# A ripple-attention block with FFN: head by head from a resident input, instead of token tile by token tile

## Chip, cores and metric

One Trainium2 chip, all 8 cores. Each core computes one of the 8 sequences, 4096 tokens of 1024 channels, with the same program; nothing passes between cores. The metric is the device time in microseconds of the slowest core.

## What is computed

The reference, cut to what matters (S = 4096, C = 1024, 8 heads of 128):

```python
xn = layernorm(x)                                   # per token
q, k, v = split(xn @ Wqkv)                          # heads of 128
offsets = [0, 1, 2, 4, ..., 4096]                   # pos = t - offset, valid where >= 0
tele = softmax(q . k[pos] / sqrt(128)) @ v[pos]     # 14 keys a query
conv = causal depthwise convolution of v, 7 taps
fq, fk = elu(q) + 1, elu(k) + 1
low  = fq @ (fk^T v) / (fq . sum(fk) + 1e-6)
attn = xn + (tele + conv + low) @ Wo
xp   = xn shifted by one token
r, kk = sigmoid(mix(xn, xp, mu_r) @ W_r.T), mix(xn, xp, mu_k) @ W_k.T
ffn  = r * (relu(kk)^2 @ W_v.T)
y    = x + attn + ffn
```

The linear part needs the sum over all tokens of fk^T v before its first use.

## The kernel before

All matmuls are in bf16. A projection group is 8 matmuls of 128x512 that add up in one PSUM bank. The kernel has two phases.

Phase one runs over 8 stages of 512 tokens. `load_x` brings x tiles of 128 tokens on the SP queue into a ring of three (a_x); ScalarE sums and squares, GpSimd takes the power, VectorE normalises, TensorE transposes to a_xf. Then come 24 projection groups (V, K, Q for each head; `tensor_prog`, L494), evacuated by ScalarE. VectorE computes the convolution (`conv`, L850, products in `tap`, L828) and elu of K (`fk`), TensorE transposes v and fk and adds up fk^T v. q, k, v, conv and xn are stored to memory by GpSimd (`pool_prog`). The whole Wqkv is loaded first, as three transfers with a cast from f32 to bf16 in GpSimd's queue (L350 to L352).

Phase two runs over 32 tiles of 128 queries for all heads at once. `scores` makes the scores of the diagonal and preceding key tile (L535) and of the far tiles 2, 4, 8 and 16 back (L540), each far one a full 128x128 product of which only the diagonal is used; `exps` (L750) and `masks` keep what is wanted, `weighted` (L558) multiplies by v. `low` and `h_tiles` follow, then the groups K, R, V, W of the FFN and of Wo (`dense`, L614). Their order is written out by hand in PLACES, 32 places a stage, and `ring_users` gives each user one of three PSUM banks. K, V and q tiles are reloaded by SP (`load_tile`, `load_q`), the convolution by `load_cv`. Every engine runs its own list in order, with semaphores between them, so a wait holds up all that stands behind it on its engine.

Touched lines that the steps use: L350 to L352 and L418, L421 (weights), L647, L648, L818 (normalisation), L828, L850 (convolution), L872 (difference of tokens for the FFN mix), L695 (projection copy), L728 (copy of 387 columns), L750, L756 (exps), L940 (mask), L983 (low), L988 (elu), L1006 (gate), L1016 (adding Wo), L1027 (sum of parts), L614 (dense).

## Time and profile before

| | us |
|---|---|
| median of 3 runs | 1228.2 (1222.93 to 1229.67) |
| span of the profiled execution, slowest core | 1230.0 |
| spans of the 8 cores in it | 1186.0 to 1230.0 |
| TensorE busy | 1039.8 (85%) |
| VectorE busy | 888.3 (72%) |
| ScalarE busy | 645.2 (52%) |
| GpSimd busy | 159.7 (13%) |
| moved by DMA | 180.53 MB, 147 GB/s on average |

The profile is of one execution on core 6. Busy times are unions over an engine's instructions; matmuls are pipelined, so the mean length of one is longer than the distance between two.

### The profile page before, as it was taken

Reading aid. Unit: us, or ns where it says so; the run is one execution under the profiler, and the core shown is the slowest. Engines: PE = TensorE matmul, PEld = TensorE weight load, DVE = VectorE, ACT = ScalarE, POOL = GpSimd, SP = SyncE. Lnnn points to the kernel's source line nnn. Section 1 sums busy time; section 2 is a strip of 40 time slices with the busy share of each in tenths; the row PEclk is TensorE's granted clock in tenths of the full one; section 3 lists DMA queues with packets and bytes.
Section 4 is the critical chain, followed back from the end, with each engine's and each line's share of the span. In section 5 each row is a group of like instructions: output and inputs, shape, how many; then the busy total and the mean of one; then the engine's idle time right before and its main releaser. Section 6 shows DMA issues by size and latency. Waiting matters only on the chain.

```text
span 1230.0 us, 24458 instructions; the slowest of 8 cores (1186.0 to 1230.0 us)
## 1 busy us (share of the span) xinstructions
PE 1039.8 (85%) x7557; PEld 600.2 (49%) x7696; DVE 888.3 (72%) x1721; ACT 645.2 (52%) x1044; POOL 159.7 (13%) x180
## 2 busy tenths in 40 slices
...
GB/s 165 187 95 187 165 160 179 130 155 120 121 122 159 65 184 137 210 174 82 125 147 141 119 171 138 143 176 113 210 161 112 248 131 131 239 113 177 134 112 35
DMA packets 80747, 180.53 MB, mean 147 GB/s; under 512 B 7792, under 2 KB 24176, under 8 KB 80624
## 3 DMA queue, kind: packets, MB, share of 16 engines
...
q14 instruction: 55, 0.45, 0.1%
...
## 4 chain that ended last, share of the span: by engine, by line
PE 46%; DMA 18%; DVE 17%; issue 11%; ACT 5%; SPq 1%; DVEq 1%; another core or an unknown queue 0%; ACTq 0%; POOL 0%; POOLq 0%
PE PS L614 18%; PE PS L494 17%; DMA a_x<-x 8%; DMA b_XS<-xn_sp 7%; PE PS L558 3%; DVE b_xr L893 2%; ACT b_e L750 2%; PE PS L475 2%; DMA s_mask<-mask_t 2%; PE PS L540 2%; DVE b_x L1016 2%; PE PS L458 1%; PE PS L535 1%; DVE b_r L1006 1%; DVE b_e L933 1%
## 5 line engine op out<-in xcount | busy, mean ns | idle before, releaser
L494 PE MATMUL PS<-a_xf,a_wq 128*128 128x512 bf16 x1489 | 344.1, 381 | 5.6 <-ACT a_xf L652 1.4
L750 ACT ACTIVATE b_e<-PS,s_con 128x512 bf16<-128x512 f32 (+1 forms) x368 | 219.7, 632 | 190.0 <-PE PS L540 156.1
L494 PEld LDWEIGHTS PS<-a_xf,a_wq 128*128 128x128 bf16 x1536 | 147.5, 99 | 164.9 <-issue 7.5
L614 PE MATMUL PS<-s_wv,b_ka 128*128 128x512 bf16 x487 | 120.7, 389 | 44.0 <-DVE b_r L1006 37.1
L614 PE MATMUL PS<-b_xk,s_wk 128*128 128x512 bf16 x493 | 116.5, 379 | 16.9 <-DVE b_x L1016 13.1
L614 PE MATMUL PS<-b_wo,b_hf 128*128 128x512 bf16 x490 | 119.6, 387 | 10.4 <-DVE b_hf L1037 9.8
L614 PE MATMUL PS<-s_wr,b_xr 128*128 128x512 bf16 x486 | 117.3, 382 | 4.8 <-DVE b_x L1016 2.0
L850 DVE TENSOR_TENSOR a_cv<-a_cv,a_tmp 128x2048 bf16<-128x2048 bf16 x96 | 117.0, 1219 | 3.1 <-DVE a_cv L850 3.1
L828 DVE TENSOR_SCALAR a_tmp<-a_vh,s_cw 128x512 bf16<-128x512 bf16 x384 | 110.3, 354 | 6.1
L558 PE MATMUL PS<-b_vc,b_e 128*128 128x129 bf16 x1288 | 95.0, 221 | 2.5 <-DVE b_e L940 2.4
L805 DVE TENSOR_SCALAR s_mean<-s_sum 128x2 f32<-128x2 f32 x16 | 3.1, 192 | 128.8 <-ACT a_junk L648 128.8
L438 POOL DMA_DIRECT2D y<-b_x x32 | 18.1, 565 | 579.3 <-DVE b_x L1016 532.8
L614 PEld LDWEIGHTS PS<-s_wv,b_ka 128*128 128x128 bf16 x512 | 47.7, 99 | 92.8 <-issue 49.4
L540 PEld LDWEIGHTS PS<-b_q,b_kc 128*128 128x128 bf16 x784 | 63.3, 98 | 55.1 <-issue 0.7
L721 ACT ACTIVATE b_ka<-PS 128x512 bf16<-128x512 f32 x64 | 38.2, 597 | 89.0 <-PE PS L614 88.9
L540 PE MATMUL PS<-b_q,b_kc 128*128 128x128 bf16 x784 | 82.9, 219 | 0.9
L933 DVE TENSOR_TENSOR b_e<-b_e,s_mask 128x1536 uint16<-128x1536 uint16 x64 | 70.4, 1101 | 17.8 <-ACT b_e L750 17.5
L768 ACT ACTIVATE b_r<-PS 128x512 f32<-128x512 f32 x64 | 38.3, 598 | 83.2 <-PE PS L614 61.5
L425 POOL TENSOR_TENSOR b_ka<-b_ka 128x512 bf16<-128x512 bf16 x64 | 75.0, 1176 | 47.5 <-ACT b_ka L721 47.2
L558 PEld LDWEIGHTS PS<-b_vc,b_e 128*128 128x128 bf16 x1288 | 78.6, 98 | 2.8 <-issue 2.6
L614 PEld LDWEIGHTS PS<-b_xk,s_wk 128*128 128x128 bf16 x512 | 47.0, 97 | 65.4 <-issue 18.0
L614 PEld LDWEIGHTS PS<-b_wo,b_hf 128*128 128x128 bf16 x512 | 47.7, 99 | 61.4 <-issue 17.0
...
## 6 DMA issues: line engine op xcount, KB each, us to landing
...
b_kc<-k_sp SPq DMA_DIRECT2D x72, 256.0 KB, 3.7
a_x<-x SPq DMA_DIRECT2D x32, 512.0 KB, 10.5
b_x<-x SPq DMA_DIRECT2D x32, 512.0 KB, 5.7
y<-b_x POOLq DMA_DIRECT2D x32, 512.0 KB, 2.9
v_sp<-a_vt POOLq DMA_DIRECT2D x8, 1032.0 KB, 7.1
xn_sp<-a_xf POOLq DMA_DIRECT2D x8, 1024.0 KB, 17.7
k_sp<-a_k POOLq DMA_DIRECT2D x8, 1024.0 KB, 9.0
```

The source lines that it names most:

```text
L425: e.tensor_tensor(b_ka[:, b, :], b_ka[:, b, :], b_ka[:, b, :], ALU.mult).then_inc(SM["po_ka"], 1)
L475: last = e.matmul(bank(5 + h // 3, 129 * (h % 3), 129 * (h % 3) + 129), a_fkt[:, j, h, :], a_vt[:, j, h, :], start=(st == 0 and h % 3 == 0 ...
L494: last = e.matmul(bank(n % 3), a_wq[:, kc, 128 * m:128 * (m + 1)], a_xf[st % 2][:, kc, :], start=(kc == 0), stop=(kc == 7), skip_group_che ...
L540: last = e.matmul(bank(b, 128 * i, 128 * i + 128), b_kc[:, far_slot(r, FAR[i]), h, :], b_q[:, r % 4, h, :], start=True, stop=True, skip_gr ...
L558: last = e.matmul(out, b_e[:, u % 3, c:c + 128], b_vc[:, slot, h, :], start=(i == 0), stop=(i == len(cols) - 1), skip_group_check=True)
L614: last = e.matmul(bank(n % 3), lhs, rhs, start=(kc == 0), stop=(kc == 7), skip_group_check=True)
L721: e.activation(b_ka[:, b, :], bank(n % 3), AF.Relu, scale=float(np.sqrt(0.5))).then_inc(SM["ac_k"], 1)
L750: e.activation(dst, src, AF.Exp, bias=s_con[:, 0:1], scale=SCL).then_inc(SM["ac_e"], 1)
L768: e.activation(b_r[:, 512 * d[2]:512 * d[2] + 512], bank(n % 3), AF.Tanh, scale=0.5).then_inc(SM["ac_r"], 1)
L828: inst = e.tensor_scalar(out[:, :, i, :], src, s_cw[:, h, j:j + 1], None, ALU.mult)
L850: inst = e.tensor_tensor(acc, acc, a_tmp[:, j % 2], ALU.add)
L933: e.tensor_tensor(eb, eb, s_mask[:], ALU.bitwise_and).then_inc(SM["dv_m"], 1)
```

## The change

The whole program is written anew for the same result. Only the frame stays (the same inputs, five engine programs, one launch).

- The normalised, transposed input (xnT, all 4096 tokens in bf16, 64 KB a partition) stays in the chip's memory. The x phase loads 32 tiles through a ring of four, with mean and variance by bn_stats on VectorE, and computes V, K and Q of head 0 (P0) between the transposes.
- After it, heads come one by one, h = -1 to 7, in slots: 16, then 48 each, 54 in the last. Each slot has half a projection group of the next head (`dense_at`) and small steps of this one. Head 1's Q is in the pass h = -1, its V in slots 0 to 15 of head 0, its K in slots 16 to 31 of head 0.
- Far offsets (32 to 2048) become a band on groups of 128 tokens that are 32 apart (`group`, 32 groups); near offsets (0 to 16) a window of 128 keys for 112 queries (37 windows). The far result (with its denominator) is stored in token order (`store_f`), loaded again in windows (`load_fw`), and added by a product with the identity in `near_values`. v goes the same way (`store_vs`, `load_vw`).
- The result of a head is transposed and stored (ht_sp), as is v transposed (vt_sp). The FFN and Wo follow after the last head, 8 stages of 32 groups; the convolution is done there, its products by ScalarE (`taps`), its sums by VectorE (`conv_add`).
- Weights are laid out on the host so that each partition reads one run; a head's Wqkv is loaded as it is needed.
- There are three PSUM banks for projections, two for scores and transposes (A), three for values (W); in the FFN all eight.

The diff, cut to its core (of removed code the names alone):

```diff
-def dense_at(g):
...
-def ring_users():
...
+def fs_at(s):
+    return s if s < FCH else None
+def fw_at(s):
+    return s - 4 if 0 <= s - 4 < FCH else None
+def lo_at(s):
+    return s - 9 if 0 <= s - 9 < NCH else None
+def tv_at(h, s):
+    if h < 0:
+        return s // 2 if s in (0, 2, 4, 6) else None
+    return (s - 18) // 2 if s in (18, 20, 22, 24) and h < H - 1 else None
+def tf_at(h, s):
+    if h < 0:
+        return (s - 8) // 2 if s in (8, 10, 12, 14) else None
+    return (s - 41) // 2 if s in (41, 43, 45, 47) and h < H - 1 else None
+def kv_at(h, s):
+    if h < 0:
+        return (0, (s - 11) // 2) if s in (11, 13) else None
+    if s in (0, 2):
+        return (h, 2 + s // 2)
+    return (h + 1, (s - 44) // 2) if s in (44, 46) and h < H - 1 else None
+def ns_at(s):
+    return (s - 19) // 2 if s % 2 == 1 and 0 <= s - 19 < 2 * NCH else None
+def nw_at(s):
+    return (s - 23) // 2 if s % 2 == 1 and 0 <= s - 23 < 2 * NCH else None
+def ht_at(h, s):
+    if s in (0, 2, 4) and h > 0:
+        return (h - 1, 10 + s // 2)
+    if s % 2 == 0 and 28 <= s and (s - 28) // 2 < (NCH if h == H - 1 else 10):
+        return (h, (s - 28) // 2)
+    return None
+def nslots(h):
+    return 16 if h < 0 else (54 if h == H - 1 else 48)
+def dense_at(h, s):
+    if h < 0:
+        return ("Q", 1, s // 2)
+    if h == 0:
+        return ("VK"[s // 16], 1, s % 16 // 2) if s < 32 else None
+    if h == H - 1:
+        return ("FK", 0, (s - 24) // 2) if 24 <= s < 40 else None
+    return (("V", "K", "Q")[s // 16], h + 1, s % 16 // 2) if s < 48 else None
...
+P0 = (("V", 0), ("K", 0), ("Q", 0))
+FFO = (("R", 0, 0), ("R", 0, 1), ("V", 0, 0), ("V", 0, 1), ("R", 1, 0), ("R", 1, 1), ("V", 1, 0), ("V", 1, 1),
+       ("W", 0, 0), ("W", 0, 1), ("R", 2, 0), ("R", 2, 1), ("V", 2, 0), ("V", 2, 1), ("W", 1, 0), ("W", 1, 1),
+       ("R", 3, 0), ("R", 3, 1), ("V", 3, 0), ("V", 3, 1), ("W", 2, 0), ("W", 2, 1), ("W", 3, 0), ("W", 3, 1))
...
+    xnT, A0 = at("xnT", [128, H, XW], BF16, o)
+    wq0, o = at("wq0", [128, 8, 384], BF16, o)
+    wq1, o = at("wq1", [128, 8, 384], BF16, o)
...
+        def store_vt(h):
+            e.wait_ge(SM["ac_d"], DN[("V", h, 7)] + 1)
+            e.dma_start(out=vt_sp[h], in_=vT[:]).then_inc(SM["d_vt"], 16)
+        def store_vs(h):
+            e.wait_ge(SM["ac_tv"], 4 * h + 4)
+            e.dma_start(out=v_sp[h, 16:4112, :].rearrange("(i b) c -> i b c", b=NGR), in_=vP[:]).then_inc(SM["d_vs"], 16)
+        def load_vw(h):
+            e.wait_ge(SM["d_vs"], 16 * (h + 1))
+            if h > 0:
+                e.wait_ge(SM["pe_w"], WN[("NW", h - 1, NCH - 1)] + 1)
+            else:
+                e.wait_ge(SM["dv_ln"], NT)
+            e.dma_start(out=vW[0:112], in_=v_sp[h, 0:4144, :].rearrange("(j p) c -> p j c", p=WQ)).then_inc(SM["d_vwa"], 16)
+            e.dma_start(out=vW[112:128], in_=v_sp[h, 112:4256, :].rearrange("(j p) c -> p j c", p=WQ)[0:16]).then_inc(
+                SM["d_vwb"], 16)
+        def store_f(h):
+            e.wait_ge(SM["ac_fe"], FCH * (h + 1))
+            e.dma_start(out=f_sp[h, 0:S, :].rearrange("(i b) c -> i b c", b=NGR), in_=fP[:]).then_inc(SM["d_fs"], 16)
+        def load_fw(h):
+            e.wait_ge(SM["d_fs"], 16 * (h + 1))
+            if h > 0:
+                e.wait_ge(SM["pe_w"], WN[("NW", h - 1, NCH - 1)] + 1)
+            e.dma_start(out=fW[0:112], in_=f_sp[h].rearrange("(j p) c -> p j c", p=WQ)).then_inc(SM["d_fw"], 16)
+        def load_hF(st):
+            if st >= 2:
+                e.wait_ge(SM["dv_mx"], st)
+            e.wait_ge(SM["d_hta"], 16 * H)
+            e.wait_ge(SM["d_htb"], 16 * H)
+            e.dma_start(out=h_of(st), in_=ht_sp[:, :, 512 * st:512 * st + 512].rearrange("h p c -> p h c")).then_inc(SM["d_hF%d" % (st % 2)], 16)
...
+        e.wait_ge(SM["po_init"], 1)
+        e.wait_ge(SM["d_z"], 48)
+        store_vt(0)
+        store_vs(0)
+        for h in range(H):
+            load_vw(h)
+            if h > 0:
+                store_ht(h - 1, 1)
+            if h < H - 1:
+                store_vt(h + 1)
+            else:
+                load_xs(0)
+            store_f(h)
+            load_fw(h)
+            if h < H - 1:
+                store_vs(h + 1)
+            store_ht(h, 0)
+        e.wait_ge(SM["pe_w"], WN[("NW", H - 1, NCH - 1)] + 1)
+        e.wait_ge(SM["dv_h"], NCH * H)
+        load_vF(0)
+        e.wait_ge(SM["pe_a"], AN[("HT", H - 1, NCH - 1)] + 1)
+        load_xx(0)
+        load_xx(1)
+        store_ht(H - 1, 1)
+        load_hF(0)
+        load_hF(1)
+        load_xs(1)
...
+        def load_wq(h):
+            if h >= 2:
+                e.wait_ge(SM["pe_d"], last_dense(h - 2))
+            e.dma_start(out=wq[h % 2][:], in_=wqkv_d[h]).then_inc(SM["d_wq%d" % (h % 2)], 16)
...
+        e.wait_ge(SM["pe_w"], WN[("NW", H - 1, NCH - 1)] + 1)
+        e.dma_start(out=wo[:], in_=wo_d).then_inc(SM["d_wo"], 16)
...
+        def far_scores(h, c):
+            b = a_bank(("FS", h, c))
+            e.wait_ge(SM["ac_d"], max(DN[("Q", h, 7)], DN[("K", h, 7)]) + 1)
+            for i in range(ngrp(c)):
+                last = e.matmul(bank(b, 128 * i, 128 * i + 128), group(kT[h % 2], 16, 3 * c + i), group(qT[h % 2], 0, 3 * c + i),
+                                start=True, stop=True, skip_group_check=True)
+            last.then_inc(SM["pe_a"], 1)
+        def near_values(h, c):
+            b = w_bank(("NW", h, c))
+            e.wait_ge(SM["dv_mn"], NCH * h + c + 1)
+            if c == 0:
+                e.wait_ge(SM["d_vwa"], 16 * (h + 1))
+                e.wait_ge(SM["d_vwb"], 16 * (h + 1))
+                e.wait_ge(SM["d_fw"], 16 * (h + 1))
+            n = nwin(c)
+            e.matmul(bank(b, 0, 129 * n), s_id[:], fW[:, 3 * c:3 * c + n, :].rearrange("p j c -> p (j c)"),
+                     start=True, stop=False, skip_group_check=True)
+            for i in range(n):
+                last = e.matmul(bank(b, 129 * i, 129 * i + 129), eb[:, e_near(h, c) % EB, 128 * i:128 * i + 128], vW[:, 3 * c + i, :],
+                                start=False, stop=True, skip_group_check=True)
+            last.then_inc(SM["pe_w"], 1)
...
+        e.wait_ge(SM["d_c"], 96)
+        for st in range(NST + 1):
+            for j in range(4):
+                if st < NST:
+                    x_tiles(4 * st + j)
+                if st > 0 and j < len(P0):
+                    dense((P0[j][0], P0[j][1], st - 1))
+        e.wait_ge(SM["po_init"], 1)
+        for h in range(-1, H):
+            for s in range(nslots(h)):
+                d = dense_at(h, s)
+                if d is not None:
+                    dense(d, s % 2)
+                if h >= 0 and ht_at(h, s) is not None:
+                    h_tiles(*ht_at(h, s))
+                if kv_at(h, s) is not None:
+                    kv(*kv_at(h, s))
+                if h >= 0 and fw_at(s) is not None:
+                    far_values(h, fw_at(s))
+                if h >= 0 and lo_at(s) is not None:
+                    low(h, lo_at(s))
+                if h >= 0 and nw_at(s) is not None:
+                    near_values(h, nw_at(s))
+                if h >= 0 and fs_at(s) is not None:
+                    far_scores(h, fs_at(s))
+                if tv_at(h, s) is not None:
+                    tv(h + 1, tv_at(h, s))
+                if h >= 0 and ns_at(s) is not None:
+                    near_scores(h, ns_at(s))
+                if tf_at(h, s) is not None:
+                    tf(h + 1, tf_at(h, s))
+        for st in range(NST):
+            for f in range(32):
+                if ffn_at(st, f) is not None:
+                    dense(ffn_at(st, f))
...
+        def far_out(h, c):
+            n = WN[("FW", h, c)]
+            e.wait_ge(SM["pe_w"], n + 1)
+            if c == 0 and h > 0:
+                e.wait_ge(SM["d_fs"], 16 * h)
+            m = ngrp(c)
+            e.copy(fP[:, 3 * c:3 * c + m, :], bank(5 + n % 3, 0, 129 * m).rearrange("p (g d) -> p g d", g=m)).then_inc(SM["ac_fe"], 1)
+        def taps(st, i):
+            j, q = i // 2, i % 2
+            k = 14 * st + i
+            if i == 0:
+                e.wait_ge(SM["d_vF"], 16 * (st + 1))
+                if st == 0:
+                    e.wait_ge(SM["dv_mx"], 1)
+            if k >= 2:
+                e.wait_ge(SM["dv_ca"], k - 1)
+            for h in range(4 * q, 4 * q + 4):
+                last = e.activation(tmp[:, i % 2, h % 4, :], vF[:, h, 2 + j:514 + j], AF.Copy, scale=s_cw[:, h, j:j + 1])
+            last.then_inc(SM["ac_cp"], 1)
...
+        for i in range(14):
+            taps(0, i)
+        for st in range(NST):
+            for f in range(32):
+                d = ffn_at(st, f)
+                if d is not None and d[0] == "FK":
+                    relu_k(st, f)
+                if d is not None and d[0] == "FR":
+                    tanh_r(d[1], d[2])
+                    if d[2] == 1:
+                        xx(d[1])
+                if st + 1 < NST and f % 2 == 0 and 2 <= f < 30:
+                    taps(st + 1, f // 2 - 1)
...
+        def stats(r):
+            e.wait_ge(SM["d_x%d" % (r % 4)], 16 * (r // 4 + 1))
+            e.bn_stats(s_bn[:, r % 2, 0, :], a_x[:, r % 4, 0:512])
+            n = own(e.bn_stats(s_bn[:, r % 2, 1, :], a_x[:, r % 4, 512:1024]))
+            after(n)
+            n = own(e.bn_aggr(s_mv[:, r, :], s_bn[:, r % 2, :, :].rearrange("p a b -> p (a b)")))
+            after(n)
+            e.tensor_scalar(s_ve[:, r:r + 1], s_mv[:, r, 1:2], 1e-5, None, ALU.add).then_inc(SM["dv_st"], 1)
+        def near_out(h, c):
+            n, m, p = WN[("NW", h, c)], nwin(c), wrows(c)
+            e.wait_ge(SM["pe_w"], n + 1)
+            src = PS[0:p, 512 * (5 + n % 3):512 * (5 + n % 3) + 129 * m].rearrange("p (j d) -> p j d", j=m)
+            rd = s_rd[0:p, 3 * c:3 * c + m].rearrange("p (j d) -> p j d", j=m)
+            k = own(e.reciprocal(rd, src[:, :, 128:129]))
+            after(k)
+            i = NCH * h + c - 2
+            if c >= 2:
+                e.wait_ge(SM["pe_a"], AN[("HT", h, c - 2)] + 1)
+            elif h > 0:
+                e.wait_ge(SM["pe_a"], AN[("HT", h - 1, NCH - 1)] + 1)
+            dst = t1[0:p, c % 2, 0:m, :]
+            e.tensor_tensor(dst, src[:, :, 0:128], rd.to_broadcast([p, m, 128]), ALU.mult).then_inc(SM["dv_t1"], 1)
+            e.wait_ge(SM["dv_t1"], NCH * h + c + 1)
+            e.wait_ge(SM["dv_lo"], NCH * h + c + 1)
+            e.tensor_tensor(dst, dst, t2[0:p, 3 * c:3 * c + m, :], ALU.add).then_inc(SM["dv_h"], 1)
+        def conv_add(st, i):
+            j, q = i // 2, i % 2
+            k = 14 * st + i
+            if i == 0:
+                e.wait_ge(SM["d_hF%d" % (st % 2)], 16 * (st // 2 + 1))
+            if i >= 2:
+                e.wait_ge(SM["dv_ca"], k - 1)
+            e.wait_ge(SM["ac_cp"], k + 1)
+            acc = h_of(st)[:, 4 * q:4 * q + 4, :]
+            e.tensor_tensor(acc, acc, tmp[:, i % 2, :, :], ALU.add).then_inc(SM["dv_ca"], 1)
```

## Rows read from the trace of the kernel before

**Rows 1.** The page: busy time of each engine, share of the span, instructions.

```profile
PE 1039.8 (85%) x7557; PEld 600.2 (49%) x7696; DVE 888.3 (72%) x1721; ACT 645.2 (52%) x1044; POOL 159.7 (13%) x180
```

**Rows 2.** Windows: stretch, length, busy (instructions) of each engine, clock, DMA share, GB/s.

```profile
0.00:60.00 60.00, 8.07 (x45) 4.89 (x46) 7.97 (x17) 15.85 (x25) 5.47 (x11) 1.00 1.02 175
545.00:555.00 10.00, 3.09 (x7) 1.19 (x9) 5.38 (x8) 0.00 (x0) 0.00 (x0) 0.50 0.23 73
600.00:1200.00 600.00, 546.32 (x4479) 331.72 (x4559) 491.40 (x872) 309.65 (x495) 80.60 (x84) 0.99 0.47 153
```

**Rows 3.** DMA: queues from 0 to 60 us, then issues over the run, us to landing.

```profile
q0 software_dynamic: 3164, 6.50, 74.5%
q1 hardware_dynamic: 2866, 3.99, 27.2%
...
a_x<-x SPq DMA_DIRECT2D x32, 512.0 KB, 10.5
b_x<-x SPq DMA_DIRECT2D x32, 512.0 KB, 5.7
...
v_sp<-a_vt POOLq DMA_DIRECT2D x8, 1032.0 KB, 7.1
...
b_XS<-xn_sp SPq DMA_DIRECT2D x8, 1024.0 KB, 14.0
...
b_cv<-cv_sp SPq DMA_DIRECT2D x32, 256.0 KB, 2.6
...
b_wo<-wo POOLq DMA_DIRECT2D x1, 2048.0 KB, 36.9
s_mask<-mask_t SPq DMA_DIRECT2D x1, 384.0 KB, 21.4
...
xn_sp<-zero_t SPq DMA_DIRECT2D x1, 4.0 KB, 37.0
```

**Rows 4.** Timeline of matmuls: start, length, line, tiles, count, [idle before].

```profile
76.06 0.61 PE L458 MATMUL PS<-s_id,a_vh 128*128 128x128 bf16 x8
76.51 3.62 PE L494 MATMUL PS<-a_xf,a_wq 128*128 128x512 bf16 x16
79.96 0.61 PE L458 MATMUL PS<-s_id,a_vh 128*128 128x128 bf16 x8
...
551.91 3.15 PE L614 MATMUL PS<-s_wv,b_ka 128*128 128x512 bf16 x7 [23.51 <-DVE b_r L1006]
```

**Rows 5.** Groups of instructions on DVE, x phase: busy, mean ns, idle before.

```profile
L828 DVE TENSOR_SCALAR a_tmp<-a_vh,s_cw 128x512 bf16<-128x512 bf16 x384 | 110.3, 354 | 6.1
...
L1016 DVE TENSOR_TENSOR b_x<-b_x,PS 128x512 f32<-128x512 f32 x64 | 43.7, 683 | 34.6 <-PE PS L614 32.5 <-remote 2.1
...
L818 DVE TENSOR_SCALAR a_xnb<-a_x,s_mean,s_rstd 128x1024 bf16<-128x1024 f32 x32 | 24.5, 808 | 20.1 <-POOL s_rstd L358 18.3 <-DVE a_fk L865 1.8
```

**Rows 6.** Groups of instructions on ACT: busy, mean ns, idle before.

```profile
L695 ACT CAST a_k<-PS 128x512 bf16<-128x512 f32 x64 | 37.4, 585 | 0.0
L750 ACT ACTIVATE b_e<-PS,s_con 128x384 bf16<-128x384 f32 x64 | 37.0, 579 | 40.3 <-PE PS L540 40.0
...
L756 ACT ACTIVATE b_eq<-b_q 128x1024 bf16<-128x1024 bf16 x32 | 33.9, 1059 | 0.0
```

**Rows 7.** The same for DVE adds, products, masks and elus.

```profile
L850 DVE TENSOR_TENSOR a_cv<-a_cv,a_tmp 128x2048 bf16<-128x2048 bf16 x96 | 117.0, 1219 | 3.1 <-DVE a_cv L850 3.1
...
L983 DVE TENSOR_TENSOR b_t<-PS,s_rz 128x384 bf16<-128x384 f32 x64 | 35.7, 558 | 9.1 <-DVE s_rz L976 5.8
...
L940 DVE TENSOR_TENSOR b_e<-b_e,s_mask 128x512 uint16<-128x512 uint16 x60 | 30.1, 502 | 9.0 <-ACT b_e L750 8.9
...
L1027 DVE TENSOR_TENSOR b_t<-b_t,b_t 128x1024 bf16<-128x1024 bf16 x32 | 25.0, 780 | 5.5 <-DVE b_t L964 5.5
...
L988 DVE TENSOR_SCALAR b_eq<-b_eq 128x1024 bf16<-128x1024 bf16 x32 | 13.7, 428 | 2.4 <-ACT b_eq L756 2.4
```

More of the change, by code:

```diff
@@ new lines, in ffn_at, with dense_order @@
+def ffn_at(st, f):
+    if f < 8:
+        return ("FK", st, f) if st > 0 else None
+    k, j, b = FFO[f - 8]
+    return ("F" + k, 4 * st + j, b)
+def dense_order():
+    out = []
+    for st in range(NST):
+        out += [(k, h, st) for k, h in P0]
+    for h in range(-1, H):
+        out += [dense_at(h, s) for s in range(0, nslots(h), 2) if dense_at(h, s) is not None]
+    n0 = len(out)
+    for st in range(NST):
+        out += [ffn_at(st, f) for f in range(32) if ffn_at(st, f) is not None]
+    return {d: n for n, d in enumerate(out)}, n0
@@ L219, in build_nc @@
+    xs = (xs0, xs1)
+    tmp = sl0[:].rearrange("p (q h) c -> p q h c", q=2)
     got = nc.bump_sbuf(end[0] - nc.sbuf_base + 32)
@@ new lines, in mix_r @@
+        def mix_r(st, q):
+            dd, b = d_of(st), xs[st % 2]
+            for h in range(4 * q, 4 * q + 4):
+                inst = e.tensor_scalar(dd[:, h, :], dd[:, h, :], s_mur[:, h:h + 1], None, ALU.mult)
+            if q == 0:
+                e.wait_ge(SM["dv_xk"], st + 1)
+            n = own(inst)
+            after(n)
+            inst = e.tensor_tensor(b[:, 4 * q:4 * q + 4, :], b[:, 4 * q:4 * q + 4, :], dd[:, 4 * q:4 * q + 4, :], ALU.add)
+            if q == 0:
+                own(inst)
+            else:
+                inst.then_inc(SM["dv_xr"], 1)
+                e.wait_ge(SM["dv_xr"], st + 1)
+                e.tensor_copy(s_rd[:, 39:40], s_con[:, 0:1]).then_inc(SM["dv_mx"], 1)
```

1501 lines of the change are left out of this document (648 added, 853 removed), and 5 rows, old and new, of the table PLACES.

## The prediction, made before the changed kernel ran

> **What bounds the kernel now.** I read the page first: the tensor engine is busy 1039.8 of 1230.0 us, vector 888, scalar 645 [rows 1]. The windows then say where the other 190 us are [rows 2]. In the first 60 us the tensor engine works 8 us while the DMA engines are full (share 1.02): the weights come through the software queue as whole matrices, and that queue takes 74.5% of the engines against 27.2% for the hardware queue that brings x [rows 3]. From 600 to 1200 us it is 91% busy with a granted clock of 0.99, the 2.4 GHz level [rows 2]. One hole stands in the middle: 23.5 us without a matmul ahead of the first group on W_v, whose weights come in late [rows 4]. So the kernel is bound by tensor work, plus 75 us of weight loading at two places.
>
> Two prices from the timeline of matmuls [rows 4]: two projection groups of 8 matmuls (128x512) take 3.45 us, from 76.51 to 79.96, so a group costs 1.73 us; eight 128x128 operations take 0.45 us, 0.057 us each. Counted from the code, both kernels need 448 groups (192 for Q, K and V, 256 behind), 775 us.
>
> **What the change does to the work.** Tensor engine: x stays in the chip's memory (xnT), and far offsets 32 to 2048 become a banded product over tokens 32 apart, near ones a window of 112 queries. Per head: 32 far scores and values each, 37 windows each for near scores, near values, low and h transposes, 32 each for tv, tf and kv, 308 small ones, 17.6 us, and 13 wide identity products (387 columns, about 0.16 us) 2.1 us. Over 8 heads and 256 x transposes the small work is 172 us, so the content is 947 us against 1040 busy now: 93 us less. That gain, and 45 us of the 60 us start, is what can be won. What can be lost is order: the new kernel is a fixed list of slots with a handshake in each, so I walk it.
>
> **x load phase.** Only two heads' weights (0.8 MB each in bf16) precede the matmuls. DVE waits for constants; the mask landed 21.4 us after its issue behind three x tiles [rows 3], here it has a queue of its own: 15 us (between 12 and 27). Per tile DVE does two bn_stats (no row; nearest is a 512-wide f32 pass, 0.68 us, I take 0.6), the normalisation 0.81 and three short ones, 2.65 us with handshakes [rows 5]. The ring of four x buffers lets about two tiles' time pass between an issue and its use; a lone 512 KB x tile lands in 5.7 us [rows 3], so a tile takes (5.7 + 0.5) / 2 = 3.1 us. 32 tiles: 99 us. With the last three projections and an elu: ends at 120 us. The V, K and Q projections of head 0 lie inside. Slots of the pass "-1" (head 1's Q, 14 us, with 80 small) add 20: **140**.
>
> **A head (0 to 6).** Slots 0 to 15 hold on ACT 11 exps of 384 (0.58), 11 copies of 387 (no row; a little under the exp, 0.49), 8 projection copies (0.585) and 4 exps of 1040 (1.06): 20.7 us; the tensor engine has 8 groups and 108 small ones, 20.0 us [rows 4, 6]. I take 22 with handshakes. Slots 16 to 22 are tensor bound: 3.5 groups, some 45 small, 8.7 us. So the first near_values, slot 23, is reached at 30.7 us. It waits for fW, the far results reordered through memory. Its chain: the last far copy at slot 15 (22 us); store_f on SP, issued right behind store_vt, 2.1 MB together: one such megabyte takes 7.1 us [rows 3], the pair I take at 10; landed at 32.7. Then load_fw: 112 x 37 = 4144 rows of 258 bytes, 259 per DMA engine. The trace has no such rows. Bound above: 1 KB rows, two loads behind each other, 128 rows per engine in 14.0 us less 2 fixed (a short load lands in 2.6 in all), 94 ns each. Bound below: the 4-byte zero rows landed at 6.68 + 37.0 = 43.7, 16.5 us after the mask on the same queue, 64 per engine, 258 ns each; the software queue's packets took 60 x 16 x 0.745 / 3164 = 226 ns, so one of them between any two leaves 32 ns [rows 3]. By bytes between the ends: 48 ns. 259 x 48 ns + 2 = 14.5 us: fW is there at 47.2. **The tensor engine stalls 16.5 us per head** and everything behind it in its queue too, the next head's projections included, though nothing in them needs fW.
>
> The Trainium skill prices it lower: "DMA: Bandwidth & Descriptors", section "Why small descriptors are slow (HBM only)", has a fixed overhead of about 3 cycles per packet on top of one per 32 bytes. For 258 unaligned bytes I work out an estimate of 20 ns from it, a load of 7.2 us, a stall of 9 and 1231 in all; no row here shows it.
>
> Slots 23 to 47: DVE has 13 near_out (0.18 + 0.56 + an add of about 0.4, with handshakes 1.4), 10 masks (0.50 for 512 columns, 0.40 for 384), 10 ht_out (0.37) and 4 elus (two passes of 0.43 and one of 0.78, 1.65), 32 us; the tensor engine 12.5 groups and the rest, 32.5 [rows 4, 6, 7]. Even, so I take 34 us. A head: 47.5 + 34 = 81.5; without the stall 65. Head 0 has no projections in slots 32 to 47 but the same DVE work, so the same length. Seven: 570 us, at **710**. Spills and reloads fit beside it (7 MB in 81.5 us are 86 GB/s, against 153 on average in phase two now [rows 2]). The K projection of head 1, 14 us of tensor time, lies in slots 16 to 31 of head 0; in the x phase the loads would have covered it, here it is part of the 81.5.
>
> **Head 7.** No projections before slot 24; DVE also builds the first FFN inputs (one difference over 4096 columns, about twice an add of 2048, 2.4; 16 passes of 0.35, 4 adds of 1.22: 13 us) and 13 low_out of 1.04 [rows 5, 7]: 16 + 27 + 28 = 71 us. The last near value at **781**.
>
> **The seam and FFN stage 0.** The convolution moves to the FFN: 56 taps of 512 per stage on ACT (about 0.6, half a 1024-wide pass of 1.06 plus its fixed part) and 14 DVE adds of 1.22 in turn [rows 6, 7]. Before the first W group: wo is asked for only when the last near value is done (20 to 37 us to land; 36.9 for this matrix now), and vF, two x tiles, ht and hF queue beside that software traffic, so hF lands about 30 us on; then 12 of the 14 tap sets at 2.4 us, 29 us; the three tap sets for stage 1 that stand ahead of the first tanh on ACT, 7 us. The tensor engine has done its eight free banks (14 us) and stands from then on. Then ACT has 36 us for the rest of the stage. 30 + 1 + 29 + 8 + 36 = 104 us where the matmuls need 41.5: **885**.
>
> **FFN stages 1 to 7.** 32 groups are 55.3 us; ACT has 33.6 of taps, 16 of 0.6 and 4 of 1.25, 48 us; DVE 46. Tensor bound, 56 each, 392 us; last tile 5 us: **1282**. This is set against the span of 1230.0; the three runs' median is 1228.2, so I take nothing off but round: **1280 us**, 4% slower. Savings of about 93 us of tensor work and 45 of start are eaten by the stalls (115), the seam (62) and an x phase that costs 120 where its projections need 42.
>
> **The rivals.**
> *Cheap rows* (the other side, and where the Trainium skill's rule points). Place: load_fw. If rows take 32 ns and the two stores 5 us, the stall is 16.5 - 5 - 4 = 7.5 us per head, 1282 - 63 = 1219, faster. It decides at a stall under 8 us. With none at all: 1282 - 115 = 1167. For it: 256 KB in rows of 2 KB land in 2.6 us [rows 3], so a DMA is quick when little else runs. Against: 258 bytes from scattered places on eight cores at once. Chance 0.2.
> *Dear rows.* 94 ns each: 12 us more per head, 1366. Chance 0.13.
> *Strided reads.* far scores, tv and tf read columns 64 bytes apart, 128 such reads per head; if a read costs double, 7 us per head, part of it under stalls: 1300 to 1340. No matmul here reads so. The Trainium skill speaks for it: "SBUF — State Buffer", section "Door 1: The DMA port swizzle", says that accesses to a new 16-byte line each pay a penalty. Chance 0.12.
> *A starved x phase.* x tiles landed in 10.5 us at the median while spills ran [rows 3]: (10.5 + 0.5) / 2 = 5.5 per tile, 77 us more, 1359. Against: nothing but x runs then. Chance 0.08.
> *The seam is well hidden* (weights and hF in 15 us, stage 0 in 80): 1255. Chance 0.07.
> After a standstill the granted clock was 0.50 for 10 us of work [rows 2], the lower level of 1.2 GHz; at 16 us stalls this may cost 2 us per head, and is in the range.
>
> **How the numbers follow.** Forecast 0.40, its own range 1245 to 1320; the others as given. Below 1180 lies only a stall near zero with all else as summed, about 1 in 10; above 1370 two dear cases at once, about 1 in 10: range 1180 to 1370. A change within 0.5% (1222 to 1234) can't be told from none here. Faster: cheap rows and the low end of the seam case, 0.22; same 0.06; slower 0.72.
>
> **What would show it.** In the trace after: near_values' first matmul of each head idle 10 us or more, released by DMA fW; fW landing near 14 us after issue (7 would be cheap rows, 26 dear ones); x phase ending near 120; no matmul for some 40 us ahead of the first W group, then ACT as releaser; FFN stages of 56 us. I am wrong if the near values wait for DVE instead, or if heads last 65 us.

## The result, and the profile after

The changed kernel takes 1618.6 us (median of 3 runs, 1616.6 to 1618.9) against 1227.4 us (5 runs, 1222.9 to 1229.7) for the kernel before on the same chip: a ratio of 1.319, interval 1.315 to 1.324. A program on all 8 cores runs in a slower state at times, with a lower granted clock on some cores (here 1622.8 to 1643.8 us, three runs), and all times and differences in this document are of runs in the faster one. The forecast was slower, which it is, but 1280 us and a range up to 1370: the time is about 250 us beyond the range. The direction was right and most of the loss lay where I had not looked.

From the page of the changed kernel, its span, busy times, the granted clock in 40 slices and the DMA packets (they answer to [rows 1]):

```profile
span 1617.3 us, 21961 instructions; the slowest of 8 cores (1575.6 to 1617.3 us)
PE 1079.2 (67%) x6290; PEld 561.0 (35%) x6408; DVE 793.4 (49%) x1762; ACT 782.9 (48%) x1241; POOL 141.1 (9%) x155
...
PEclk9999878998989898998758658879697969888799
...
DMA packets 118721, 144.48 MB, mean 89 GB/s; under 512 B 74936, under 2 KB 99640, under 8 KB 115008
```

TensorE is busy about as long as before (1079 against 1040 us, with the clock lower: 0.85 on average on this core), so most of the 387 us that the span has grown by are idle time. The windows of the same run (they answer to [rows 2]) say where; columns are the stretch, its length, busy (instructions) of PE, PEld, DVE, ACT, POOL, then clock, DMA share, GB/s:

```profile
0.00:20.00 20.00, 0.00 (x0) 0.00 (x0) 0.00 (x0) 0.00 (x0) 6.83 (x17) 1.00 0.86 183
20.00:108.00 88.00, 56.52 (x378) 30.18 (x384) 76.00 (x162) 43.84 (x52) 32.55 (x30) 0.96 0.60 176
108.00:137.00 29.00, 26.24 (x182) 14.98 (x187) 5.94 (x14) 16.48 (x23) 2.77 (x3) 1.00 0.48 101
413.00:445.00 32.00, 27.20 (x180) 15.48 (x181) 17.05 (x53) 19.65 (x36) 0.53 (x1) 1.00 0.49 81
445.00:475.00 30.00, 19.57 (x132) 11.37 (x134) 9.72 (x35) 10.40 (x16) 0.00 (x0) 0.77 0.56 142
475.00:505.00 30.00, 25.16 (x204) 14.97 (x207) 19.69 (x59) 16.59 (x25) 0.00 (x0) 1.00 0.05 18
875.00:1005.00 130.00, 38.20 (x147) 15.29 (x151) 43.35 (x53) 62.13 (x100) 0.54 (x1) 0.65 0.49 84
1362.00:1450.00 88.00, 57.50 (x250) 25.42 (x255) 42.83 (x57) 47.16 (x76) 12.13 (x12) 0.83 0.33 84
1537.00:1617.00 80.00, 69.48 (x316) 31.15 (x320) 31.73 (x40) 29.39 (x44) 11.80 (x15) 0.98 0.25 86
```

The x load (20 to 108) leaves TensorE idle for 31 of 88 us. Within a head it works 27.2 of 32 us ahead of the fW wait, 19.6 of 30 around it, at a clock of 0.77, and 25.2 of 30 behind it. The seam (875 to 1005) has 38 of 130 us of work, at 0.65. A middle FFN stage (1362 to 1450) is 57.5 of 88 us busy, and in the last one (1537 to 1617), which has no next stage to prepare, 69.5 of 80.

Read against my steps, with the starts that SP's issues give (vW of head 0 at 137.15, xs of head 7 at 799, vF at 874.67) and the first FK group of stage 1 at 1018.7:

| stretch | predicted us | measured us | difference |
|---|---|---|---|
| x phase and pass -1 | 140 | 137 | -3 |
| heads 0 to 6 | 570 | 641 | +71 |
| head 7 | 71 | 96 | +25 |
| seam and FFN stage 0 | 104 | 144 | +40 |
| FFN stages 1 to 7, tail | 397 | 599 | +202 |
| sum | 1282 | 1617 | +335 |

Six tenths of the error lie in the FFN stages, which I had called bound by TensorE at 56 us each: from one stage's FK groups to the next's they take 88.7 us on average (1018.7 to 1551.1, six stages). What ends the waits in them, from the list of waits (total us, count, longest):

```profile
ACT sl L849 <- DMA vF<-vt_sp: 214.7, 8, 40.8
POOL ka L494 <- ACT ka L819: 187.9, 26, 31.6
...
PE PS L581 <- POOL ka L494: 167.8, 7, 35.0
DVE xnT L1059 <- DMA xnT<-ht_sp: 163.8, 6, 35.8
...
PE PS L654 <- DMA fW<-f_sp: 92.0, 8, 15.1
ACT b_x L835 <- DMA b_x<-x: 92.0, 16, 8.0
PE PS L581 <- ACT b_r L830: 81.6, 2, 80.6
...
DVE sl L1059 <- DMA sl<-ht_sp: 44.1, 1, 44.1
```

The same list for SP's own queue:

```profile
SPq L416 <- DMA y<-b_x: 612.4, 30, 61.4
```

And SP's timeline around the end of a stage (start, length, line, transfer):

```profile
1362.45 30.22 SPq L417 DMA_DIRECT2D b_x<-x  x4
1392.76 0.61 SPq L400 DMA_DIRECT2D xs<-xnT  x1
1393.45 0.62 SPq L405 DMA_DIRECT2D vF<-vt_sp  x1
1394.27 2.93 SPq L412 DMA_DIRECT2D xnT<-ht_sp  x1
```

SP waits 612 us for y stores in all. `load_xx` of a tile waits until the y of two tiles before is stored (line 416), and the loads of the next stage's inputs stand behind four of these in SP's queue. At 1362 the first of the four goes out, the fourth at 1392.7, when the stage is over; only then are xs, vF and hF asked for. ACT, whose list has the first taps of the stage after ahead of most relus, stands meanwhile (its timeline; in brackets the wait ahead of the instruction and what ended it):

```profile
1412.37 2.56 ACT L849 ACTIVATE sl<-vF,s_cw 128x512 bf16<-128x512 bf16 x4 [25.31 <-DMA vF<-vt_sp]
1414.83 1.06 ACT L819 ACTIVATE ka<-PS 128x512 bf16<-128x512 f32 x2
1415.79 2.55 ACT L849 ACTIVATE sl<-vF,s_cw 128x512 bf16<-128x512 bf16 x4
1418.23 1.06 ACT L819 ACTIVATE ka<-PS 128x512 bf16<-128x512 f32 x2
```

TensorE's timeline in the same stage:

```profile
1392.14 3.62 PE L581 MATMUL PS<-wr,xs 128*128 128x512 bf16 x16
1424.12 1.86 PE L581 MATMUL PS<-wv,ka 128*128 128x512 bf16 x4 [28.36 <-POOL ka L494]
```

That is 25 us for vF, then relus and taps in turn, then the squares on GpSimd, then the V groups: TensorE idle for 28.4 us (25 to 35 in six stages, 1.6 in the last, which has no taps for a next one).

### The profile page after: what moved, and what is told of

Read it like the earlier page. It is cut to its first block, busy times and chain, and to the rows that moved or that the text cites. A ratio compares the mean times of both kernels' runs of the same rounds, so it can differ in the third digit from the quotient of the medians.

```text
span 1617.3 us, 21961 instructions; the slowest of 8 cores (1575.6 to 1617.3 us)
## 1 busy us (share of the span) xinstructions
PE 1079.2 (67%) x6290; PEld 561.0 (35%) x6408; DVE 793.4 (49%) x1762; ACT 782.9 (48%) x1241; POOL 141.1 (9%) x155
## 4 chain that ended last, share of the span: by engine, by line
PE 38%; DMA 26%; DVE 12%; issue 11%; ACT 8%; SPq 3%; POOL 1%; DVEq 1%; ACTq 0%; POOLq 0%; another core or an unknown queue 0%
PE PS L581 27%; DMA vF<-vt_sp 8%; ACT sl L849 6%; DMA fW<-f_sp 6%; DMA f_sp<-fP 4%; PE PS L615 3%; DMA y<-b_x 3%; DVE b_x L1077 2%; DVE t L996 2%; DMA ht_sp<-hT 2%; DMA b_x<-x 1%; DVE s_bn L910 1%; PE PS L665 1%; DVE hT L1011 1%; SPq L372 1%
## 5 line engine op out<-in xcount | busy, mean ns | idle before, releaser
L581 PE MATMUL PS<-xnT,wq 128*128 128x512 bf16 x1461 | 393.5, 394 | 5.5 <-ACT xnT L718 1.3
L849 ACT ACTIVATE sl<-vF,s_cw 128x512 bf16<-128x512 bf16 x448 | 282.2, 711 | 223.3 <-DMA vF<-vt_sp 214.7
L581 PE MATMUL PS<-wv,ka 128*128 128x512 bf16 x503 | 130.3, 414 | 175.6 <-POOL ka L494 167.8
L1059 DVE TENSOR_TENSOR xnT<-xnT,sl 128x2048 bf16<-128x2048 bf16 x84 | 103.5, 1233 | 225.5 <-DMA xnT<-ht_sp 163.8
L581 PEld LDWEIGHTS PS<-xnT,wq 128*128 128x128 bf16 x1536 | 145.1, 102 | 124.5 <-issue 16.1
L581 PE MATMUL PS<-xk,wk 128*128 128x512 bf16 x500 | 120.7, 395 | 17.1 <-DVE b_x L1077 16.4
L581 PE MATMUL PS<-wr,xs 128*128 128x512 bf16 x501 | 117.3, 384 | 3.5 <-DVE b_x L1077 2.3
L799 ACT ACTIVATE eb<-PS,s_con 128x384 bf16<-128x384 f32 (+1 forms) x104 | 59.0, 568 | 122.1 <-PE PS L642 122.0
L494 POOL TENSOR_TENSOR ka<-ka 128x512 bf16<-128x512 bf16 x64 | 76.7, 1218 | 188.0 <-ACT ka L819 187.9
L581 PE MATMUL PS<-wo,sl 128*128 128x512 bf16 x128 | 30.2, 391 | 85.5 <-ACT b_r L830 80.6
L581 PE MATMUL PS<-wo,xnT 128*128 128x512 bf16 x373 | 85.1, 379 | 0.6
L791 ACT ACTIVATE eb<-PS,s_con 128x384 bf16<-128x384 f32 (+1 forms) x88 | 50.5, 574 | 69.6 <-PE PS L615 66.0
## 6 DMA issues: line engine op xcount, KB each, us to landing
fW<-f_sp SPq DMA_DIRECT2D x8, 1044.1 KB, 10.1
vF<-vt_sp SPq DMA_DIRECT2D x8, 1040.0 KB, 18.3
```

What stands on the lines that cost most here:

```text
L494: e.tensor_tensor(ka[:, b, :], ka[:, b, :], ka[:, b, :], ALU.mult).then_inc(SM["po_ka"], 1)
L581: last = e.matmul(bank(dbank(n)), lhs, rhs, start=(kc == 0), stop=(kc == 7), skip_group_check=True)
L791: e.activation(eb[:, e_far(h, c) % EB, 0:m], bank(3 + n % 2, 0, m), AF.Exp, bias=s_con[:, 0:1], scale=SCL).then_inc(SM["ac_ef"], 1)
L799: e.activation(eb[:, e_near(h, c) % EB, 0:m], bank(3 + n % 2, 0, m), AF.Exp, bias=s_con[:, 0:1], scale=SCL).then_inc(SM["ac_en"], 1)
L849: last = e.activation(tmp[:, i % 2, h % 4, :], vF[:, h, 2 + j:514 + j], AF.Copy, scale=s_cw[:, h, j:j + 1])
L1059: e.tensor_tensor(acc, acc, tmp[:, i % 2, :, :], ALU.add).then_inc(SM["dv_ca"], 1)
```

## The experiments

Most runs change one thing in the changed kernel; e6, e9, e10 and e11 each add one to an earlier run. Times are device times of the slowest core, medians, each with the ratio to the kernel before on the same chip in the same call. "Less" is measured against the changed kernel's 1618.6 us, or against the run that an edit is added to. The runs come from four calls; stretches that an edit does not touch agree to 4 us between them (the last near value is done at 874.7 in the changed kernel and at 875.7, 877.2, 878.6 and 878.6 in e1, e2, e6 and e9), so a difference below some 5 us says nothing.

**1. ACT issues the loads (e1).**

```diff
-            if st > 0 and st + 1 < NST:
-                load_xs(st + 1)
...
-                    load_hF(st + 1)
+            if st == 0:
+                load_vF(1)
...
+                if st + 2 < NST and f == 22:
+                    e.wait_ge(SM["dv_mx"], st + 2)
...
+                if st + 2 < NST and f == 29:
+                    e.wait_ge(SM["ac_cp"], 14 * (st + 2))
+                    e.dma_start(out=vF[:], in_=vt_sp[:, :, 512 * st + 1024:512 * st + 1544].rearrange("h p c -> p h c")).then_inc(
+                        SM["d_vF"], 16)
+                    e.wait_ge(SM["pe_d"], DN[("FR", 4 * st + 3, 1)] + 1)
+                    e.dma_start(out=xs[st % 2][:], in_=xnT[:, :, 512 * st + 1025:512 * st + 1537]).then_inc(SM["d_xs%d" % (st % 2)], 16)
```

> Theory (queue order): in the FFN the loads of vF, hF and xs for the next stage stand on SP behind four loads of x tiles, each of which waits for the y store of two tiles before; so they are asked for only when the stage is over, ACT waits for vF with the relus of the next stage behind it, GpSimd's squares wait for those and TensorE for the squares, 28 to 35 us a stage. Here ACT issues the same loads itself, at places 22 and 29 of a stage; SP keeps the x tiles alone. Theory: six stages of 87 us fall to about 60, the whole to about 1455 us. Rival (slow landing): the loads take 18 us to land whatever asks for them, as their rows are 1 KB; issued 10 us ahead of use they still leave 8 us or more a stage: about 1500. Rival (ACT or DVE work itself is the bound of a stage): 1600 or more.

1538.7 us, ratio 1.245 (1.233 to 1.256): 80 us less. A stage is 74.4 us (FK of stage 1 at 1022.7, of stage 7 at 1469.3), 14.3 less for each of six. So the queue order costs what the theory says in kind, though about half in size. vF lands in 10.8 us instead of 18.3: it now goes out ahead of xs, which follows it by 0.5 us and takes 15.2 us where it took 7.0. The rival, slow landing from any queue, holds for a part that stays: the single buffer of vF can be filled only when the last taps are done, and TensorE still waits 7.5 to 19 us a stage for the squares.

**2. One of four taps (e2).**

```diff
-            for h in range(4 * q, 4 * q + 4):
+            for h in range(4 * q + 3, 4 * q + 4):
```

> The changed kernel with one of each four convolution products on ACT (the others are left out, so the convolution in the output is not whole); all loads, waits and sums stay. It takes 26 us of ACT work from each FFN stage. Theory (the late loads on SP set a stage's length): vF still lands 18 us after the stage's end, only the 7 us of products between its landing and the last relu and some later waits go: stages from 87 to about 71 us, with the seam about 1475 us in all. Rival (ACT's products are the bound): stages fall to TensorE's 56 us, about 1370.

1570.0 us, ratio 1.269 (1.230 to 1.308): 49 us less, although 448 activations of 0.71 us were cut to a quarter. A stage is still 83.9 us (999.3 to 1502.4, six stages). The theory had 71 and a total of 1475, so it missed by 95 us, and the rival's 56 is further off still: ACT's work is not the bound of the changed kernel's stages, and even less of it comes through than the theory allowed. The list of waits of this run:

```profile
ACT sl L849 <- DMA vF<-vt_sp: 229.0, 8, 39.4
...
DVE xnT L1059 <- DMA xnT<-ht_sp: 164.5, 6, 35.1
PE PS L581 <- POOL ka L494: 158.8, 7, 33.8
```

The wait for vF is even longer than with all taps, 229 us, and TensorE still waits 23 to 34 us for the squares in six stages.

**3. Taps behind the relus (e6, on top of e1).**

```diff
+TAPF = (8, 10, 11, 13, 14, 16, 17, 19, 20, 22, 23, 25, 26, 28)
...
-                if st + 1 < NST and f % 2 == 0 and 2 <= f < 30:
-                    taps(st + 1, f // 2 - 1)
+                if st + 1 < NST and f in TAPF:
+                    taps(st + 1, TAPF.index(f))
```

> As the run in which ACT issues the loads (1538.7 us, stages of 73 us), but the products for the next stage stand at places 8 to 28 instead of 2 to 28, behind all eight relus. Theory: the wait for vF (some 10 us a stage) then lies beside the K groups and no relu stands behind it; the squares come in time, and a stage falls by 8 to 10 us to 64: about 1480. Rival (ACT's work and the x tiles' ring of two bound the second half of a stage, which now has all 44 us of it beside 36 us of TensorE): no gain, 1530 or more.

1530.9 us, ratio 1.237 (1.198 to 1.277): 8 us less than e1, and a stage is 72.9 us. The theory's step came true (TensorE's wait for the squares is 0.3 to 1.5 us in a stage where it was 7.5 to 19), but the gain did not: the rival's "no gain, 1530 or more" is what was measured. What had been behind it, from the waits and from ACT's timeline of one stage:

```profile
ACT b_x L834 <- DMA b_x<-x: 115.7, 22, 9.0
...
PE PS L580 <- DVE b_r L1075: 77.9, 21, 7.1
...
ACT sl L848 <- DMA vF<-vt_sp: 70.8, 4, 39.5
```

```profile
1168.96 1.24 ACT L834 ACTIVATE b_x<-b_x,s_nmr,s_one 128x1024 f32<-128x1024 f32 x1 [5.16 <-DMA b_x<-x]
...
1193.79 1.24 ACT L834 ACTIVATE b_x<-b_x,s_nmr,s_one 128x1024 f32<-128x1024 f32 x1 [3.53 <-DMA b_x<-x]
...
1222.18 1.24 ACT L834 ACTIVATE b_x<-b_x,s_nmr,s_one 128x1024 f32<-128x1024 f32 x1 [7.33 <-DMA b_x<-x]
```

The x tiles' ring of two had taken over: ACT waits 3.5 to 7.3 us three times a stage for a tile, 116 us in all.

**4. Four x tiles (e9, on top of e6).** From tile 6 on two more tiles lie where the attention result of stage 0 was (sl1).

```diff
+    def bi(r):
+        return r % 2 if r < 4 else r % 4
...
-            if r >= 2:
-                e.wait_ge(SM["d_y%d" % (r % 2)], 16 * (r // 2))
+            if uses(r) > 1:
+                e.wait_ge(SM["d_y%d" % bi(r)], 16 * (uses(r) - 1))
```

> The run with loads issued by ACT and later products (1530.9 us, stages of 72.9 us), and from stage 1 on a ring of four x tiles in the FFN instead of two (two lie where the first stage's attention result was). Theory (ring): an x tile can be asked for only when the y of two tiles before is stored, 3 us, and takes 4 to land; ACT waits 116 us for them in that run, 16 a stage, with tanh and products behind. With four these waits go, a stage falls to TensorE's 56 to 62 us: about 1445. Rival (ACT and VectorE work, 48 and 46 us a stage and unevenly placed, is the bound by now): stages stay above 68 us, above 1500.

1453.5 us, ratio 1.168 (1.164 to 1.173): 77 us less. ACT's wait for x tiles is down:

```profile
ACT b_x L846 <- DMA b_x<-x: 15.3, 3, 7.3
```

From stage 1's first FK group (1021.3) to the end (1451.4) it is 430 us, 61.4 for each of seven stages against 85.5 in the changed kernel (1018.7 to 1617.3). So these 168 us were lost to three things: a stage's inputs behind x tiles on SP, taps ahead of relus on ACT, and a ring that lets SP ask for an x tile only when a y is stored. TensorE is now busy 392.9 of the 430 us, about the 392 us that I had summed for seven stages; the other 37 us are short waits, which no run took apart.

**5. fW from the head's start (e4).** It loads other data (v), so the wait is gone without a race.

```diff
-            e.wait_ge(SM["d_fs"], 16 * (h + 1))
+            e.wait_ge(SM["d_vs"], 16 * (h + 1))
...
-            e.dma_start(out=fW[0:112], in_=f_sp[h].rearrange("(j p) c -> p j c", p=WQ)).then_inc(SM["d_fw"], 16)
+            e.dma_start(out=fW[0:112], in_=v_sp[h, 16:4160, :].rearrange("(j p) c -> p j c", p=WQ)).then_inc(SM["d_fw"], 16)
...
             load_vw(h)
+            load_fw(h)
...
             store_f(h)
-            load_fw(h)
```

> The windows of the far result (fW) are loaded at the head's start, from v instead of the far result, so the far part of the output is another; everything else is as in the changed kernel. Theory (the reordering through memory stalls TensorE): the waits ahead of the first identity product, 92 us over 8 heads, vanish and the total falls by 70 to 92 us, to about 1530 to 1550. Rival (the stall only covers work that VectorE is behind with): it falls by less than 40 us, above 1577.

1528.2 us, ratio 1.236 (1.224 to 1.248): 90 us less, where the waits showed 92; none is left. The last near value is done at 778.1 instead of 874.7. Hardly anything else was hidden under these stalls. A head without the stall takes 78.4 us.

**6. Contiguous far scores (e3).**

```diff
-                last = e.matmul(bank(b, 128 * i, 128 * i + 128), group(kT[h % 2], 16, 3 * c + i), group(qT[h % 2], 0, 3 * c + i),
+                last = e.matmul(bank(b, 128 * i, 128 * i + 128), kT[h % 2][:, 16 + 128 * (3 * c + i):144 + 128 * (3 * c + i)], qT[h % 2][:, 128 * (3 * c + i):128 * (3 * c + i) + 128],
```

> The far scores read 128 contiguous columns of k and q instead of every 32nd, so the far weights are those of other tokens. Theory (strided reads cost TensorE time): three far scores now take 0.65 us from start to start against 0.17 for near ones; they fall to about 0.17, which is 5 us a head, and slots 0 to 10 get shorter: total 1577 to 1600. Rival (ScalarE or the handshakes bound these slots): the far scores get faster by the same amount but the total stays within 10 us of 1617.

1596.3 us, ratio 1.291 (1.280 to 1.303): 22 us less; seven heads take 617 us instead of 641. Three far scores of the changed kernel, then of this run (timelines of TensorE; the next line's start gives the time from start to start):

```profile
415.18 0.81 PE L615 MATMUL PS<-qT,kT 128*128 128x128 bf16 x3
415.81 1.04 PE L581 MATMUL PS<-xnT,wq 128*128 128x512 bf16 x4
```

```profile
402.38 0.33 PE L615 MATMUL PS<-qT,kT 128*128 128x128 bf16 x3
402.55 1.03 PE L581 MATMUL PS<-xnT,wq 128*128 128x512 bf16 x4
```

0.63 us against 0.17. So the strided reads cost 5 us of TensorE a head, of which 3 to 3.5 come through.

**7. Head 1's K projection back beside the x load (e5).** This undoes the one placement that the change's description names.

```diff
-P0 = (("V", 0), ("K", 0), ("Q", 0))
+P0 = (("V", 0), ("K", 0), ("Q", 0), ("K", 1))
...
-        return ("VK"[s // 16], 1, s % 16 // 2) if s < 32 else None
+        return ("V", 1, s % 16 // 2) if s < 16 else None
```

> The K projection of head 1 (8 groups, 14 us of TensorE) is put back beside the x load, and head 0 keeps V alone. Theory: TensorE idles 31 of 88 us in the x phase, which VectorE sets at 2.7 us a tile, so the groups fit in there and head 0 gets shorter by 8 to 14 us: 1603 to 1610. Rival (head 0 is bound by stalls, VectorE and ScalarE, or the x phase grows as much): within 4 us of the changed kernel.

1629.5 us, 11 more than the changed kernel; ratio 1.318 (1.303 to 1.334) against 1.319: no gain, and no difference that this can tell (5 of the 11 us lie in heads 1 to 6, which the edit does not touch). The x phase does not grow (vW of head 0 goes out at 136.9 against 137.15), so the eight groups do fit there. But head 0 does not shrink either, 91.7 us against 90.0. TensorE gets to the first identity product of head 0 at the same time, 175.7 us in both, and waits longer there, 18.45 us against 12.71 (first this run, then the changed kernel):

```profile
194.13 0.48 PE L654 MATMUL PS<-fW,s_id 128*128 128x387 bf16 x1 [18.45 <-DMA fW<-f_sp]
```

```profile
188.46 0.48 PE L654 MATMUL PS<-fW,s_id 128*128 128x387 bf16 x1 [12.71 <-DMA fW<-f_sp]
```

fW was late by 5.7 us: the two stores went out 2.5 us later (169.2 against 166.7), and the far result's took 13.9 us to land instead of 11.1. Behind the stall the rest of head 0 is 4.2 us shorter (34.5 us against 38.7), at a lower granted clock (0.58 against 0.70). So the forecast gain did not come, and the nearest reason in the trace is the chain of store and load, which did not get shorter with the projection; why it got longer stays open.

**8. Short elu passes (e7).** 256 of 1024 columns on VectorE.

```diff
+            fl = fl[:, 0:256]
-            e.tensor_scalar(elu[:, q % 2, 0:1024], kT[h % 2][:, 16 + 1024 * q:1040 + 1024 * q], 0.0, None, ALU.max)
+            e.tensor_scalar(elu[:, q % 2, 0:256], kT[h % 2][:, 16 + 1024 * q:272 + 1024 * q], 0.0, None, ALU.max)
```

> The changed kernel with the elu passes of VectorE on 256 of 1024 columns (the rest keep the plain exp, so the linear part is another). It takes 10 us of VectorE work from a head, in slots 2 to 8 and 33 to 39. Theory (TensorE waits there for VectorE's evacuations, with which it is behind): heads fall from 92 to about 87 us, the total to about 1577. Rival (the handshakes and TensorE itself set these slots): within 10 us of 1617.

1593.7 us (1593.6 and 1593.8), ratio 1.288 (1.249 to 1.327): 25 us less, between the theory's 40 and the rival's 10. In the profile a head lasts 87.7 us on average (vW of head 0 at 134.85, of head 7 at 748.5) against 91.6: 4 us, so VectorE's work in these slots does hold TensorE up by about 4 us a head.

**9. Three at once (e8: e6, e4 and e3).**

> Three edits at once: loads issued by ACT with the products later, fW loaded early from v, contiguous far scores (the far part of the output is another for the last two). Theory: they sit in different stretches and add up: 1480 - 92 - 24 = about 1365 us, still slower than the kernel before. Rival: each only uncovers another bound, above 1420.

1414.6 us, ratio 1.143 (1.108 to 1.178). From the measured 1530.9 of e6, less 90 and 22, one gets 1419: they add up. The miss against 1365 is the miss of e6 over again.

**10. The far result stored first (e10, on top of e9).**

```diff
-            if h < H - 1:
-                store_vt(h + 1)
-            else:
-                load_xs(0)
+            if h == H - 1:
+                load_xs(0)
             store_f(h)
             load_fw(h)
+            if h < H - 1:
+                store_vt(h + 1)
```

> The ring of four, and in the heads SP stores the far result and loads its windows before it stores the transposed v. Theory: the store of the far result then has the DMA engines to itself, it lands in about 5 us instead of 9.7, and the stall ahead of the first identity product falls by about 4 us in each of seven heads: 25 to 30 us below the ring's run. Rival (the store's time is latency, not the transfer ahead of it): within 8 us of it.

1402.4 us (two runs, 1399.7 and 1405.2), 51 less than e9; a ratio to the kernel before is not on record for it. The spans agree, 1398.1 us against 1451.4. The store of f lands in 4.2 us at the median instead of 9.8, and the waits for fW fall twice as far as expected, from 98.5 to 43.9 us:

```profile
PE PS L665 <- DMA fW<-f_sp: 43.9, 8, 13.7
```

The last near value is done at 823.3 instead of 878.6. The step is of the size of the wait that went. The edit does two things here: the store no longer shares the DMA engines with another of its size (5.6 us a head), and it no longer stands on SP behind `store_vt`'s wait for the V group of slot 15, so it goes out 31.0 us into a head instead of 33.0. The second I had not expected. The rival, that the store's time is latency, is refuted. The price is paid by v transposed, whose store now takes 13.4 us instead of 8.8, and for which no wait shows in the trace.

**11. Wo later (e11, on top of e10).**

```diff
+        e.wait_ge(SM["d_vF"], 16)
+        e.wait_ge(SM["d_hF0"], 16)
+        e.wait_ge(SM["d_hF1"], 16)
         e.dma_start(out=wo[:], in_=wo_d)
```

> As the one before, and GpSimd asks for Wo only when the first convolution input and the first two attention results have landed. Theory (contention at the seam): vF now takes 35 us to land beside W_v and Wo, whose packets go through the software queue; without Wo it lands about 15 us sooner, the seam and the total get shorter by 10 to 18 us. Rival (W_v or the load's own rows slow it, or Wo then comes too late): within 5 us.

1382.8 us (1373.6 to 1391.8), ratio 1.110 (1.103 to 1.117), 20 us less than e10; the span is 1371.7 against 1398.1. vF, asked for at 823.6, is used at 845.7, 22 us later, against 35 (823.3 to 858.2). So Wo's traffic stretched the landing by 13 us, and stage 1 begins 16 us sooner (949.0 against 965.0). That is what the edit is worth, within the 10 to 18 us of the theory; the other 10 us of the spans' difference lie in the stages behind, which it does not touch (422.7 against 433.1 us), and have no cause on record. Five repairs, and still 11% slower than the kernel before.

## Why the prediction was wrong

**The step that failed: "FFN stages 1 to 7 ... Tensor bound, 56 each, 392 us".** It counted each engine's work (TensorE 55.3, ACT 48, DVE 46) and none of the waits. Everything for the right answer was in the changed program: SP's loop puts `load_xs`, `load_vF`, `load_hF` of the next stage behind `load_xx` of this one, `load_xx` waits for y, and `relu_k` stands behind `taps` on ACT. I had looked at SP's order in the heads (store_f behind store_vt) and at the seam, not in the stages. Price: 168 of the 202 us by which the stages ran over, as experiments 1, 3 and 4 together show (80, 8 and 77 us between the medians). The work itself was summed rightly. None of the rivals held this loss either.

**The seam** was seen in kind: TensorE does its eight banks and then stands 80.6 us until tanh. I had 104 us for it, it was 144. vF landed after 35.5 us and hF, the later one as forecast, after 45 (VectorE waits for it until 919.8) where I had 30: it was asked for only at 914.25, behind the store of the last results (ht), which took 26.4 us to land beside the weights. And I had not seen that stage 1's taps need vF a second time from the same single buffer, another 21 us on ACT (a wait that ends at 971.55).

**A head, 81.5 us predicted, 91.6 measured.** The stall was the right one and its cause is shown by experiment 5, but the total came as near as it did by luck: a stall that was 5 us too long stood beside work that was 15 us too short (80.1 us without the stall, where I had 65). The rows of 258 bytes cost less than the 48 ns I took: fW lands in 10.1 us, (10.1 - 2) / 259 = 31 ns, at my lower bound of 32; the store took 9.1 of the 10 us I gave (and 22 + 10 is 32.0, not the 32.7 of my sum). TensorE came to the first near value 41.5 us into a head (454.6 less 413.1 in head 3), not 30.7, and it stalled 11.5 us at the mean, not 16.5. The miss lies in slots 0 to 15: the V group of slot 15 is done 32.4 us into head 3 (`store_vt` at 445.5), where I had 22, and slots 16 to 22 take 9 as summed. Behind the stall head 3 takes 39.9 us (464.9 to 504.75), not 34. The 11 us in slots 0 to 22 are in part strided far scores (3 us a head by experiment 6), in part passes that VectorE is late with (4 us a head over all slots by experiment 8); the rest I put down to the handshakes of two banks for scores and transposes, each short wait of 0.3 to 1.8 us, which no run took apart. After the stall TensorE runs at the lower level for a while: the window from 445 to 475 has a granted clock of 0.77, between the levels of 1.2 and 2.4 GHz.

**Head 7, 71 us predicted, 96 measured.** The far result is stored 33.7 us into the head (812.3), where I had 16. TensorE works at a granted clock of 0.59 there, and it waits up to 4.7 us at a time for VectorE's passes of the linear part, between which VectorE builds the FFN inputs. fW takes 22.1 us to land instead of 10.1, beside the FFN weights, so that the first near value comes 61.7 us into the head (840.3) and not after 43; the rest takes 34.4 us and not 28. No run took this head apart.

**Rival by rival.** *Cheap rows* had the price of a row right (32 ns) but not that of the stores, 9.1 us and not 5, and even without any stall the kernel would not be faster (experiment 5: 1528 us). "DMA: Bandwidth & Descriptors" of the Trainium skill (section "Why small descriptors are slow (HBM only)") led to an estimate of 20 ns; the trace has 31, with 2 us of fixed part taken off as in the forecast. *Dear rows* is refuted. *Strided reads* was true, at more than the doubling I took: a far score costs 0.21 us from start to start, 3.7 times a near one. It costs 22 to 25 us as it stands. Transposes, in which only the weights are strided, hardly pay: their weight load takes 150 ns instead of 98, but eight of them still take 0.5 us against 0.44. By the rule of "SBUF — State Buffer" (Trainium skill, section "Door 1: The DMA port swizzle"), that an access to a new 16-byte line pays a penalty, the trace agrees: both operands of a far score take a new line with each column. *A starved x phase*: it did not starve, x tiles landed in 3.8 us. That the phase ended near 121 us, as the 120 of my sum, was luck: VectorE began at 23.6 and not at 15, as its constants landed late, and then took 2.75 us a tile (23.6 to 108.8 for 31 tiles), by its own work with hardly a gap and not by the ring's 3.1. *The seam is well hidden* is refuted, with 144 us where it needed 80.

**Sum and content.** I had counted 947 us of TensorE work and took the 93 us less than before's 1040 for won. It is busy 1079. Part of the difference is 40 us of strided far scores (5 a head), and part lies in the stretches at a lower clock, which stand where TensorE had stood idle (0.65 around the 80 us hole, 1.00 at the end of the x phase).

What stays open: how much of a head the handshakes cost, what lengthens head 7, and why a vF load of 1 MB in 1040-byte rows takes 10.8 us in experiment 1, where hF, 1 MB in 1024-byte rows, lands in 5.4. vF has xs 0.5 us behind it and hF goes out by itself, so it may be the company or the rows; no run parts the two.
